# Attention with the key, value and query projections moved to other rounds of a group, and their evictions put beside the next scores

## The chip, the cores and the metric

The kernel runs on one core of a Trainium2 chip. The metric is device time in microseconds (us) of one execution, here the median of 3 runs. PE is TensorE, DVE is VectorE, ACT is ScalarE, POOL is GpSimd and SP is SyncE, which issues most DMAs.

## The reference, cut to what matters

One transformer layer with adaptive normalization, on 4 sequences of 512 tokens with 512 features. The change touches the attention alone.

```python
h = _layernorm(x, axis=-1) * (1 + ca) + sa
q, k, v = (h @ W + b for W, b in ((Wq, bq), (Wk, bk), (Wv, bv)))   # 16 heads of 32
q, k = apply_rope(q), apply_rope(k)
attn = softmax(einsum('bhqd,bhkd->bhqk', q, k) / sqrt(32)) * tril
out = einsum('bhqk,bhkd->bhqd', attn, v)
x = x + ga * (out @ Wo + bo)
...
x = x + gb * ffn(_layernorm(x, axis=-1) * (1 + cb) + sb)
```

The mask is applied after the softmax, so each row's maximum and sum go over all 512 keys.

## The kernel before

The program has three stages that follow each other: attention (`stage_attention`, lines 137 to 853), the output projection, and the feed-forward part. Only the first is changed. It works through 4 batches `b` of 4 groups `g`, 16 groups `m` in all, and a group is 4 heads (128 columns of the projections). A group has 4 rounds `q` (0 to 3, as the code counts them; the words "round 1" to "round 4" in the change's description are these). Round `q` takes 128 queries of the group's 4 heads:

- **Scores** (line 379): 4 matmuls, one for each head, on four strips of PE at once, into banks 0 to 3. They wait for the 4 exponentials of the round before, which read these banks.
- **Row maxima** (line 734): 4 reductions on DVE, one for each bank.
- **Exponentials** (line 543): 4 on ACT, each after its maximum, into `probs`.
- **Transposes** (line 403): `probs` of a head is transposed in `q+1` blocks of 128 on PE, into one of 2 turn banks (4 and 5) that all transposes share in turn. ACT copies the bank out to `probs_t` (line 534, `evac_probs`), and POOL masks the block on the diagonal (line 808). The first two heads of a round are transposed at its end, the last two after the scores of the next round.
- **Sums** (line 394): `probs_t` times the values, for rounds 0 and 1 together (`sums(m, 0)`, in round 3) and for rounds 2 and 3 together (`sums(m, 1)`, in round 1 of the next group).

Beside it run the projections of the next group (line 330): 12 passes each for q, k and v, all into one bank, `pr`, so that each must be evicted by ACT before the next begins (lines 503 and 508). `PROJECT` says which passes run in which round. DVE and POOL then rotate q and k (`rope_swap`, `rope_sin`, `rope_cos`, `rope_add`). The values are transposed back through a turn bank (line 351, evicted at 514), as are the inverses of the row sums (358, 521). In batches 0 to 2 the next batch is normalized: statistics on DVE (607, 612), a power on POOL, `normalize` (619), transposes of 4 blocks in the rounds of `NORM_AT` (344, evicted at 494), and a split into two parts on DVE (`split_norm`, 629 and 631). Once a batch, `mod_rows` runs 4 small matmuls through a turn bank (366, 526) and DVE adds them up (669). POOL also has 16 steps a batch of a butterfly on a weight (`fly`, 823), in the rounds of `FLY_AT`, on data that SP loads and stores.

Every engine works through its own list in order; semaphores tie the lists together. `TURN` numbers the uses of the two turn banks in the order in which PE fills and ACT empties them.

```python
PROJECT = ((("q", 0, 12),), (("k", 0, 5),), (("k", 5, 12), ("v", 0, 4)), (("v", 4, 12),))
NORM_AT = {(1, 0): 0, (1, 3): 1, (2, 0): 2, (2, 3): 3}
```

## Time and profile before

| | us |
|---|---|
| median of 3 runs (1128.78 to 1130.89) | 1130.1 |
| the profiled execution, own time | 1128.64 |
| its span, first to last instruction | 1126.9 |
| first scores of attention | 41.09 |
| first matmul of the output projection | 461.07 |

| | PE | DVE | ACT | POOL |
|---|---|---|---|---|
| busy, share of the span | 91% | 58% | 42% | 27% |

The shares are means over three unlike stages. In the feed-forward part PE is the only busy engine; in attention four engines share the work, and which of them holds up the next round has to be read from a round's own instructions. Matmuls overlap, so their starts tell more than their durations.

### The profile page before, as it was taken

What the parts mean: (1) busy time and instruction counts of PE and PEld (TensorE: products, weight loads), DVE (VectorE), ACT (ScalarE), POOL (GpSimd) and SP (SyncE); (2) the same over time, 40 slices, a digit from 0 to 9 for tenths busy, and PEclk for the clock granted to TensorE, in tenths of its full rate; (3) what the DMA queues carried; (4) which work ended last, traced back from release to release, by engine and by line L of the source; (5) the groups of instructions that cost most, each with busy time, mean ns of one, the idle gap of its engine ahead of it and who ended that gap; (6) DMA issues with size and microseconds to landing.
All of it is one profiled execution on the core that took longest, in us unless ns stands there. A gap on an engine that the chain in (4) does not pass through costs nothing. (4 is left out here: it accounts for less than half of the span.)

```text
span 1126.9 us, 15518 instructions
## 1 busy us (share of the span) xinstructions
PE 1023.4 (91%) x5637; PEld 755.6 (67%) x5637; DVE 654.2 (58%) x1042; ACT 474.6 (42%) x1089; POOL 309.0 (27%) x421
## 2 busy tenths in 40 slices
PE   4688998989888887798589999999999999999997
PEld 2455555655555554676268888888888888888886
DVE  5787778868876676256534444434444444344588
ACT  3478787887878778365421111111111111111100
POOL 1466656655674664263420000000000000000000
PEclk9999999999999998999699999999999999999999
DMA  8101131021102100534041010010100101000042
GB/s 297 64 1 57 48 123 48 10 85 47 48 10 101 41 11 11 222 131 161 1 149 38 19 38 19 1 38 19 38 19 1 56 1 38 19 1 1 1 163 80
DMA packets 29635, 63.57 MB, mean 56 GB/s; under 512 B 1836, under 2 KB 6256, under 8 KB 28024
## 3 DMA queue, kind: packets, MB, share of 16 engines
q1 hardware_dynamic: 26744, 56.27, 14.1%
q10 hardware_dynamic: 2688, 6.29, 1.5%
q8 instruction: 45, 0.74, 0.3%
q14 instruction: 30, 0.25, 0.1%
q0 software_dynamic: 128, 0.03, 0.0%
HBM read 45.80 MB, written 16.79 MB: 56 GB/s over the span
## 5 line engine op out<-in xcount | busy, mean ns | idle before, releaser
L734 DVE TENSOR_REDUCE neg_max<-bank 128x1 f32<-128x512 f32 x256 | 158.9, 682 | 68.0 <-PE bank L379 68.0
L543 ACT ACTIVATE probs<-bank,neg_max 128x512 f32<-128x512 f32 x256 | 175.6, 698 | 13.8 <-DVE neg_max L734 13.7
L1440 ACT ACTIVATE act_f<-bank,ffn_scale 128x512 f32<-128x512 f32 x64 | 44.1, 689 | 324.3 <-PE bank L1389 324.3
L1462 DVE SCALAR_TENSOR_TENSOR act_f<-bank,ffn_scale,act_f 128x512 f32<-128x512 f32 x64 | 48.0, 751 | 228.3 <-PE bank L1389 228.3
L534 ACT ACTIVATE probs_t<-bank 128x128 f32<-128x128 f32 (+3 forms) x256 | 105.7, 442 | 72.4 <-PE bank L403 72.3
L808 POOL TENSOR_SCALAR_AFFINE_SELECT probs_t<-probs_t 128x128 f32<-128x128 f32 x256 | 82.2, 331 | 145.0 <-ACT probs_t L534 143.7
L403 PEld LDWEIGHTS bank<-ident,probs 128*128 128x128 f32 x640 | 72.2, 144 | 69.2 <-issue 55.5
L1481 DVE TENSOR_TENSOR acc<-bank,acc 128x512 f32<-128x512 f32 x112 | 77.2, 690 | 53.6 <-PE bank L1407 53.5
L403 PE MATMUL bank<-ident,probs 128*128 128x128 f32 x640 | 99.7, 287 | 7.3 <-ACT probs_t L534 6.2
L1407 PE MATMUL bank<-wdn_hi,pair_x_hi 128*128 128x512 f32 x256 | 102.8, 401 | 2.2 <-DVE last_y L1506 2.2
L1389 PE MATMUL bank<-h_hi,wug_hi 128*128 128x512 f32 x256 | 101.2, 395 | 1.8 <-DVEq L1450 1.8
L1389 PE MATMUL bank<-h_hi,wug_lo 128*128 128x512 f32 x256 | 100.5, 393 | 0.0
L1389 PE MATMUL bank<-h_lo,wug_hi 128*128 128x512 f32 x256 | 100.3, 392 | 0.0
L1389 PE MATMUL bank<-h_hi,pair_w_hi 128*128 128x512 f32 x256 | 100.2, 392 | 0.0
L1407 PE MATMUL bank<-wdn_lo,pair_x_hi 128*128 128x512 f32 x256 | 100.0, 391 | 0.0
L1407 PE MATMUL bank<-wdn_hi,pair_x_lo 128*128 128x512 f32 x256 | 99.9, 390 | 0.0
L1389 PE MATMUL bank<-h_hi,pair_w_lo 128*128 128x512 f32 x256 | 99.7, 390 | 0.0
L1389 PE MATMUL bank<-h_lo,pair_w_hi 128*128 128x512 f32 x256 | 99.6, 389 | 0.0
L823 POOL TENSOR_TENSOR wdn<-wdn 128x512 f32<-128x512 f32 x64 | 89.1, 1406 | 0.3
L379 PE MATMUL bank<-qk_rot 32*128 32x512 f32 x512 | 75.2, 658 | 8.2 <-ACT probs L543 7.5
L1407 PEld LDWEIGHTS bank<-wdn_hi,pair_x_hi 128*128 128x128 f32 x256 | 48.1, 188 | 13.6 <-DVE last_y L1506 3.8
L1389 PEld LDWEIGHTS bank<-h_hi,wug_hi 128*128 128x128 f32 x256 | 48.5, 189 | 12.1 <-DVEq L1450 2.2
(203 smaller groups left out, 1841.9 us busy)
## 6 DMA issues: line engine op xcount, KB each, us to landing
wdn<-in_L_ffn_W_down SPq DMA_DIRECT2D x4, 1024.0 KB, 4.9
tile_b<-in_L_wmod SPq DMA_DIRECT2D x4, 1024.0 KB, 5.2
attn_d<-attn_out SPq DMA_DIRECT2D x16, 256.0 KB, 2.1
wd_d<-wdn SPq DMA_DIRECT2D x4, 1024.0 KB, 3.8
xs<-in_L_attn_x SPq DMA_DIRECT2D x4, 1024.0 KB, 6.8
x_d<-xs SPq DMA_DIRECT2D x16, 256.0 KB, 3.2
raw_dn<-wd_d SPq DMA_DIRECT2D x8, 512.0 KB, 3.2
raw_ug<-in_L_ffn_W_up SPq DMA_DIRECT2D x8, 512.0 KB, 3.6
```

The costliest lines, as they stand in the source:

```text
L379: ins = nc.tensor.matmul(s_bank[h][:], qk_rot[hs, m % 2, 0, q * P:(q + 1) * P], qk_rot[hs, m % 2, 1, :], start=True, stop=True)
L403: ins = nc.tensor.transpose(out[:, j * P:(j + 1) * P], probs[:, uu % HG, j * P:(j + 1) * P], t["ident"][:])
L534: nc.scalar.activation(probs_t[q // 2][:, h, 0:q + 1, q % 2 * P:(q % 2 + 1) * P], turn_bank[TURN["probs", uu] % 2][:, 0:(q + 1) * P].rearr ...
L543: nc.scalar.activation(probs[:, u % HG, :], s_bank[u % HG][:], ACT.Exp, bias=neg_max[:, m % 2, u:u + 1], accum_out=row_sum[:, m % 2, u:u + ...
L734: nc.vector.tensor_reduce(neg_max[:, m % 2, u:u + 1], s_bank[h][:], AX.X, ALU.max, negate=True).then_inc(s["neg_max_done"], 1)
L808: nc.gpsimd.affine_select(out=v, in_=v, compare_op=ALU.is_ge, fill=0.0, base=0, pattern=[[1, P]], channel_multiplier=-1).then_inc(s["maske ...
L823: nc.gpsimd.tensor_tensor(w[:, ms, op, ns], v[:, ms, 0, ns], v[:, ms, 1, ns], (ALU.add, ALU.subtract)[op]).then_inc(s["butterfly"], 1)
L1389: ins = nc.tensor.matmul(bk[ib % 2][:], w[:, which, kb, ib * P:(ib + 1) * P], h[:, kb, b * T:(b + 1) * T], start=kb == 0 and n == 0, stop= ...
L1407: ins = nc.tensor.matmul(y_bank[tt % 2][:], x[:, half, ib, ts], w[:, ib, :], start=ib == 0 and n == 0, stop=ib == EB - 1 and n == 2)
L1440: nc.scalar.activation(act_f[:, ib % 2, :], g_bank[ib % 2][:], ACT.Silu, scale=fs[:, 1, e * EB + ib:e * EB + ib + 1]).then_inc(s["silu_don ...
L1462: nc.vector.scalar_tensor_tensor(out=f, in0=u_bank[ib % 2][:], scalar=fs[:, 0, e * EB + ib:e * EB + ib + 1], in1=f, op0=ALU.mult, op1=ALU. ...
L1481: nc.vector.tensor_tensor(acc[:, at, :], y_bank[tt % 2][:], acc[:, at, :], ALU.add).then_inc(s["acc_done"], 1)
```

## The change

`PROJECT` now names one projection for a round: k of the next group in rounds 0 and 1, v in round 2, and q of the group after the next in round 3. The first 3 passes of a round stand right behind the transposes that follow the scores, the others behind the round's other transposes. Each result is evicted by ACT in the round after, before that round's exponentials. A round that puts a block other than `probs` through a turn bank is "held": its second head's transposes wait until after the next scores, and the block is evicted in the next round before the exponentials (`evac_turn`). `sums(m, 0)` moves to round 0 of the next group. The values are transposed in round 1 and the inverses in round 2. The blocks of the norm, the statistics, the modulation and the butterfly get other rounds, and SP issues the loads of `wdn` and `x` at other places. Before the first group, q of group 1 is projected too.

```diff
-        PROJECT = ((("q", 0, 12),), (("k", 0, 5),), (("k", 5, 12), ("v", 0, 4)), (("v", 4, 12),))
+        PROJECT = (("k", 1, 0, 9), ("k", 1, 9, 12), ("v", 1, 0, 12), ("q", 2, 0, 12))
-        NORM_AT = {(1, 0): 0, (1, 3): 1, (2, 0): 2, (2, 3): 3}
-        MOD_AT = (0, 3)
+        NORM_AT = {(0, 3): 0, (1, 1): 1, (1, 3): 2, (2, 0): 3}
+        MOD_AT = (0, 1)
...
+        def held(m, q):
+            g = m % G
+            return q in (1, 2) or m // G < B - 1 and (g, q) in NORM_AT or (g, q) == MOD_AT
...
@@ def _(pe), ahead of the loop @@
+            project("q", 1, 0, 3 * KB)
@@ def _(pe), a round @@
                     scores(m, q)
+                    if u0 and held(*divmod(m * NT + q - 1, NT)):
+                        probs_transposes(u0 - 3)
                     if u0:
                         probs_transposes(u0 - 2)
                         probs_transposes(u0 - 1)
+                    if q == 0 and m:
+                        sums(m - 1, 0)
+                    kind, ahead, lo, hi = PROJECT[q]
+                    begun = min(hi, lo + 3)
+                    if m + ahead < M:
+                        project(kind, m + ahead, lo, begun)
+                    if q == 1:
+                        v_transposes(m)
+                    if q == 2 and m:
+                        inv_transposes(m - 1)
...
+                    if m + ahead < M and begun < hi:
+                        project(kind, m + ahead, begun, hi)
...
-                    if q == 3:
-                        sums(m, 0)
                     probs_transposes(u0)
-                    probs_transposes(u0 + 1)
+                    if not held(m, q):
+                        probs_transposes(u0 + 1)
@@ def _(act), a round @@
+                    if late:
+                        evac_turn(*divmod(m * NT + q - 1, NT))
                     if u0:
                         evac_probs(u0 - 4)
+                        if not late:
+                            evac_probs(u0 - 3)
+                    if q == 0 and m < M - 1:
+                        evac_qk(m + 1, 0)
+                    if q == 2 and m < M - 1:
+                        evac_qk(m + 1, 1)
+                    if q == 3 and m < M - 1:
+                        evac_v(m + 1)
+                    if late:
                         evac_probs(u0 - 3)
...
@@ def _(dve), a round @@
-                    if q == 2 and m:
+                    if q == 3 and m:
                         normalize_output(m - 1)
...
+                    if ahead and (g, q) in ((1, 1), (1, 3)):
+                        split_norm(b + 1, q // 2)
+                    if ahead and (g, q) == (2, 1):
+                        split_norm(b + 1, 2)
+                        split_norm(b + 1, 3)
```

How the lists move shows in group 6 (`b` = 1, `g` = 2). PE around the scores of its round 3, before (L379 scores, L403 transposes of `probs`, L330 projection passes):

```order
L330 MATMUL bank<-ht_odd_lo,wk_hi 128x512
L330 MATMUL bank<-ht_odd_hi,wk_lo 128x512
L330 MATMUL bank<-ht_odd_hi,wv_hi 128x512
L330 MATMUL bank<-ht_odd_lo,wv_hi 128x512
L330 MATMUL bank<-ht_odd_hi,wv_lo 128x512
L330 MATMUL bank<-ht_odd_hi,wv_hi 128x512
L403 MATMUL bank<-ident,probs 128x128 x6
L379 MATMUL bank<-qk_rot 128x512 x4
```

The same engine from the scores of its round 2 on, with the change (L397 scores, L421 transposes of `probs`, L348 passes, L376 transposes of the inverses; 8 more passes of v follow, then 3 transposes and the next scores):

```order
L397 MATMUL bank<-qk_rot 128x512 x4
L421 MATMUL bank<-ident,probs 128x128 x6
L348 MATMUL bank<-ht_odd_hi,wv_hi 128x512
L348 MATMUL bank<-ht_odd_lo,wv_hi 128x512
L348 MATMUL bank<-ht_odd_hi,wv_lo 128x512
L376 MATMUL bank<-ident,inv_wide 128x128 x4
L348 MATMUL bank<-ht_odd_hi,wv_hi 128x512
```

The end of k and the start of v in one round are gone; three heads' transposes, not two, now follow the scores, and all 12 passes of v stand in one round.

ACT over round 2, before (L534 evictions of `probs_t`, L543 exponentials, L514 values, L503 k):

```order
L534 ACTIVATE probs_t<-bank 128x2x128 x3
L543 ACTIVATE probs,row_sum<-bank,neg_max 128x512 x2
L534 ACTIVATE probs_t<-bank 128x2x128
L514 ACTIVATE v_sb<-bank 128x512
L543 ACTIVATE probs,row_sum<-bank,neg_max 128x512
L503 ACTIVATE qk_raw<-bank,cols 128x512
L543 ACTIVATE probs,row_sum<-bank,neg_max 128x512
```

ACT over the same round with the change (L562 evictions of `probs_t`, L584 exponentials, L542 values, L531 k):

```order
L542 ACTIVATE v_sb<-bank 128x512
L562 ACTIVATE probs_t<-bank 128x2x128
L531 ACTIVATE qk_raw<-bank,cols 128x512
L562 ACTIVATE probs_t<-bank 128x2x128 x2
L584 ACTIVATE probs,row_sum<-bank,neg_max 128x512 x2
L562 ACTIVATE probs_t<-bank 128x2x128
L584 ACTIVATE probs,row_sum<-bank,neg_max 128x512 x2
```

The evictions of the values and of k have left the run of the four exponentials and stand ahead of it.

DVE in rounds 1 and 2 of that group with the change (L775 maxima, L670 and L672 the split of the norm, L680 and L684 the rotation):

```order
L775 TENSOR_REDUCE neg_max<-bank 128x1 x4
L670 CAST pair_x_hi<-ht_f 128x512
L672 TENSOR_TENSOR pair_x_lo<-ht_f,pair_x_hi 128x512
L670 CAST pair_x_hi<-ht_f 128x512
L672 TENSOR_TENSOR pair_x_lo<-ht_f,pair_x_hi 128x512
L775 TENSOR_REDUCE neg_max<-bank 128x1 x4
L680 STREAM_SHUFFLE qk_swap<-qk_raw 128x512
L684 TENSOR_TENSOR qk_swap<-qk_swap,rope_sin 128x512
```

Before, the two splits stood in rounds 0 and 3, and round 1 had a rotation; now both stand between the maxima of rounds 1 and 2.

## Rows read from the trace of the kernel before

**Rows 1.** Windows: stretches of attention; busy us (xcount) by engine, PEclk, DMA, GB/s.

```profile
41.09:67.26 26.17, 20.41 (x129) 12.10 (x128) 20.01 (x35) 19.20 (x51) 12.15 (x19) 1.00 0.00 1
67.26:143.71 76.45, 68.23 (x509) 43.97 (x509) 59.41 (x87) 61.64 (x164) 49.74 (x75) 1.00 0.12 39
143.71:348.14 204.43, 182.93 (x1361) 116.53 (x1360) 157.69 (x242) 163.55 (x435) 126.19 (x195) 1.00 0.16 58
348.14:398.47 50.33, 45.22 (x338) 28.42 (x337) 31.41 (x51) 39.80 (x108) 27.33 (x48) 1.00 0.14 54
398.47:426.06 27.59, 23.71 (x166) 14.59 (x165) 19.73 (x30) 19.44 (x54) 17.65 (x27) 0.94 0.03 10
426.06:461.04 34.98, 23.34 (x173) 12.83 (x172) 18.52 (x30) 24.86 (x64) 12.98 (x26) 0.80 0.12 46
```

**Rows 2.** Timeline of PE, group 5: start, us, instruction, count, idle before and releaser.

```profile
169.49 1.14 PE L379 MATMUL bank<-qk_rot 32*128 32x512 f32 x8
170.56 1.09 PE L403 MATMUL bank<-ident,probs 128*128 128x128 f32 x8
171.99 0.63 PE L344 MATMUL bank<-ident,tile_a 128*128 128x128 f32 x4 [0.34 <-ACT probs_t L534]
172.38 0.48 PE L330 MATMUL bank<-ht_odd_hi,pair_w_hi 128*128 128x512 f32 x1
...
175.26 0.38 PE L403 MATMUL bank<-ident,probs 128*128 128x128 f32 x2
175.74 1.14 PE L379 MATMUL bank<-qk_rot 32*128 32x512 f32 x8
...
179.31 1.72 PE L394 MATMUL bank<-probs_t,v_sb 128*32 128x256 f32 x32
...
181.55 1.14 PE L379 MATMUL bank<-qk_rot 32*128 32x512 f32 x8
...
187.69 0.50 PE L330 MATMUL bank<-ht_odd_hi,wv_hi 128*128 128x512 f32 x1 [1.80 <-ACT qk_raw L503]
...
189.47 1.14 PE L379 MATMUL bank<-qk_rot 32*128 32x512 f32 x8
```

**Rows 3.** Timeline of ACT, group 5.

```profile
171.25 0.60 ACT L534 ACTIVATE probs_t<-bank 128x512 f32<-128x512 f32 x1 [0.43 <-PE bank L403]
171.75 0.68 ACT L543 ACTIVATE probs<-bank,neg_max 128x512 f32<-128x512 f32 x1
...
172.41 0.69 ACT L543 ACTIVATE probs<-bank,neg_max 128x512 f32<-128x512 f32 x1
...
174.87 0.72 ACT L543 ACTIVATE probs<-bank,neg_max 128x512 f32<-128x512 f32 x1
...
183.09 0.38 ACT L534 ACTIVATE probs_t<-bank 128x256 f32<-128x256 f32 x1 [1.00 <-PE bank L403]
```

**Rows 4.** Timeline of DVE, groups 0 and 5.

```profile
44.70 1.27 DVE L607 BATCH_NORM_STATS2 stats<-tile_a 128x6 f32<-128x512 f32 x2
...
53.60 0.38 DVE L612 BATCH_NORM_AGGREGATE mean_var<-stats 128x2 f32<-128x6 f32 x4 [0.57 <-DVE stats L607]
...
170.70 2.48 DVE L734 TENSOR_REDUCE neg_max<-bank 128x1 f32<-128x512 f32 x4 [0.91 <-PE bank L379]
...
173.51 0.43 DVE L654 COPY inv_wide<-row_inv 128x512 f32<-128x512 f32 x1 [0.17 <-DVE row_inv L649]
...
179.68 0.75 DVE L639 STREAM_SHUFFLE qk_swap<-qk_raw 128x512 f32<-128x512 f32 x1
180.47 1.40 DVE L643 TENSOR_TENSOR qk_swap<-qk_swap,rope_sin 128x512 f32<-128x512 f32 x1
```

**Rows 5.** Single lines of DVE: ns min/median/max, first and last start.

```profile
L629 DVE CAST pair_x_hi<-ht_f x8: 418/828/1298, 21.5 to 219.9; 128x512 fp32r<-128x512 f32 x8
L631 DVE TENSOR_TENSOR pair_x_lo<-ht_f,pair_x_hi x8: 691/1165/1650, 22.0 to 221.2; 128x512 fp32r<-128x512 f32 x8
L619 DVE TENSOR_SCALAR tile_a<-tile_a,mean_var,rstd x16: 539/544/1525, 11.1 to 270.5; 128x512 f32<-128x512 f32 x16
```

More of the change, by code:

```diff
@@ L208, in stage_attention @@
         M = B * G
-        PROJECT = ((("q", 0, 12),), (("k", 0, 5),), (("k", 5, 12), ("v", 0, 4)), (("v", 4, 12),))
-        NORM_AT = {(1, 0): 0, (1, 3): 1, (2, 0): 2, (2, 3): 3}
-        MOD_AT = (0, 3)
+        PROJECT = (("k", 1, 0, 9), ("k", 1, 9, 12), ("v", 1, 0, 12), ("q", 2, 0, 12))
+        NORM_AT = {(0, 3): 0, (1, 1): 1, (1, 3): 2, (2, 0): 3}
+        MOD_AT = (0, 1)
         FLY_LEVELS, FLY_PIECES = 4, 4
         FLIES = FLY_LEVELS * FLY_PIECES
-        FLY_AT = {(0, 3): (0, 2), (1, 0): (2, 4), (1, 1): (4, 5), (1, 3): (5, 7), (2, 0): (7, 9), (2, 1): (9, 10),
-                  (2, 3): (10, 12), (3, 0): (12, 14), (3, 1): (14, 15), (3, 3): (15, 16)}
+        FLY_TWICE = ((1, 1), (2, 1), (3, 1))
+        FLY_ROUNDS = [(g, q) for g in range(G) for q in range(NT) if (g, q) >= (0, 3)]
+        FLY_AT = {}
+        for at in FLY_ROUNDS:
+            done = sum(len(pieces) for pieces in FLY_AT.values())
+            FLY_AT[at] = range(done, done + 1 + (at in FLY_TWICE))
         def pr_use(kind, m):
             return 3 * m + "qkv".index(kind)
+        def held(m, q):
+            g = m % G
+            return q in (1, 2) or m // G < B - 1 and (g, q) in NORM_AT or (g, q) == MOD_AT
         def turn_uses():
@@ L295, in _ @@
                         s["out_scale_loaded"], 16)
+                if g == 2 and b < B - 1:
+                    load_x(b + 2)
                 if m == M - 2:
@@ L322, in project @@
                 if lo == 0 and m:
-                    pe.wait_ge(s["pr_free"], pr_use(kind, m))
+                    pe.wait_ge(s["pr_free"], pr_use(kind, m) if (kind, m) != ("q", 1) else 1)
                 if lo == 0 and not m:
@@ L437, in _ @@
                     scores(m, q)
+                    if u0 and held(*divmod(m * NT + q - 1, NT)):
+                        probs_transposes(u0 - 3)
                     if u0:
@@ L448, in _ @@
                         mod_rows(b)
-                    if m + 1 < M:
-                        for kind, lo, hi in PROJECT[q]:
-                            project(kind, m + 1, lo, hi)
-                    if q == 1 and m:
-                        sums(m - 1, 1)
-                    if q == 3:
-                        sums(m, 0)
                     probs_transposes(u0)
-                    probs_transposes(u0 + 1)
+                    if not held(m, q):
+                        probs_transposes(u0 + 1)
             probs_transposes(M * U - 2)
@@ L460, in _ @@
             inv_transposes(M - 1)
+            sums(M - 1, 0)
             sums(M - 1, 1)
@@ L536, in evac_probs, with evac_turn @@
                                      ACT.Copy).then_inc(s["turn_free"], 1)
+            def evac_turn(m, q):
+                b, g = divmod(m, G)
+                if b < B - 1 and (g, q) in NORM_AT:
+                    evac_norm(b + 1, NORM_AT[g, q])
+                elif (g, q) == MOD_AT:
+                    evac_mod(b)
+                elif q == 1:
+                    evac_turned_v(m)
+                elif q == 2 and m:
+                    evac_inv(m - 1)
             def exponent(uu):
@@ L559, in _ @@
                     u0 = m * U + q * HG
+                    late = m * NT + q and held(*divmod(m * NT + q - 1, NT))
+                    if late:
+                        evac_turn(*divmod(m * NT + q - 1, NT))
                     if u0:
                         evac_probs(u0 - 4)
+                        if not late:
[7 more added lines that the diff above has]
+                    if late:
                         evac_probs(u0 - 3)
[L563 to L566 removed]
                     if u0:
@@ L844, in _ @@
                         mask(u0 - 1)
-                    if m + 1 < M and q in (1, 2):
-                        rope_cos(m + 1, q - 1)
-                    if b < B - 1 and (g, q) == ((0, 0) if m else (0, 1)):
-                        power(b + 1)
+                    if m == 0 and q == 0:
+                        power(1)
+                    if b < B - 2 and (g, q) == (3, 3):
+                        power(b + 2)
                     if (g, q) in FLY_AT:
-                        for i in range(*FLY_AT[g, q]):
+                        for i in FLY_AT[g, q]:
                             fly(b, i)
```

88 lines of the change are left out of this document (39 added, 49 removed).

## The prediction

> **What bounds the kernel now.** The page's shares mix three stages, so I first read windows over attention [rows 1]: in the 204.43 us of batches 1 and 2 PE is busy 182.93, ACT 163.55, DVE 157.69, and PEclk is 1.00. No engine is full; what counts is which one ends a round last. For that I read the timelines of one group, engine by engine. Group 5 lasts 26.51 us: its rounds start at 169.49, 175.74, 181.55 and 189.47 [rows 2], so they take 6.25, 5.81, 7.92 and 6.53 (to 196.00). The eight groups of batches 1 and 2 take 25.55 on the average [rows 1], so group 5, with two norm blocks and DVE's addition of the modulation, is among the longer ones.
>
> Two loops limit a round. The **ACT loop**: the first maximum is done 1.21 + 0.68 after the scores start (170.70 less 169.49 [rows 2, 4]), ACT starts an exponential every 0.66 (171.75, 172.41), and the next scores start 0.87 after the fourth does (174.87, 175.74 [rows 2, 3]). With the one eviction that stands between them, and nothing else, that is 5.0 (blocks of 128) to 5.6 (blocks of 512). Everything else that ACT does amid the exponentials is paid in full: 0.5 for values, inverses or a norm block, 0.6 for k. The **PE loop**: 1.07 from the scores to the transposes, about 0.12 a transpose (two last 0.38, eight 1.09), 2.88 for 12 passes (172.38 to 175.26), 1.7 for the 32 matmuls of the second sums and so 0.8 for the 16 of the first [rows 2]. Round 2 shows the two tied together: PE stands 1.80 before it may start v, since k's eviction is held up behind three exponentials (the row at 187.69 [rows 2]), and then still has passes and transposes to run.
>
> **The change, round by round.** It takes k, values, inverses and norm blocks out of the exponentials, and v out of the wait for k. In exchange a late round (one behind a held round) has a handover on PE's path: the second head's transposes, ACT's eviction of them, and only then the fourth head's transposes and the projection. Transposes to the start of the eviction take 0.47 for blocks of 256 and 0.69 for 512 (183.09 less 181.55 + 1.07; 171.25 less 170.56), the eviction 0.38 and 0.60, and PE follows 0.14 after it (171.99 less 171.85) [rows 2, 3]. Of these PE has work for about half: some 0.5 a late round is idle, and there are 38 (rounds 2 and 3 of all groups, round 0 of groups 1 and 2 in three batches). Its bounds are 0 and 1.0; I take 0.5, which the rows give.
>
> - *Round 0.* Not late: ACT's loop, with q's eviction in the place that v's had, 5.58 (6.25 less the 0.66 of a norm block). PE needs 1.07 + 0.96 + 0.9 for the first sums + 2.2 for 9 passes + 0.4, or 5.5. Late (`g` = 1): the handover ends at 2.5, then 0.45 + 0.9 + 2.2 + 0.4: 6.45. With the norm block of `g` = 2: 6.8.
> - *Round 1.* PE has 3 passes, values and second sums, 4.8 in all, so ACT's loop sets it: 5.0. With the values back amid the exponentials (`g` = 0 and 1) 5.45, and in `g` = 0 the modulation's matmuls make PE's 5.75. It is 5.81 now, PE's.
> - *Round 2.* Handover to 2.05, then 0.25 + 0.8 for 3 passes + 0.4 inverses + 2.2 + 0.4: 6.1, PE's; ACT's would be 5.2.
> - *Round 3.* Handover to 2.3, then 0.35 + 2.88 + 0.98: 6.5, PE's, with or without a norm block (a held round has four transposes fewer). ACT's would be 5.65.
>
> DVE must be back in time for the next maxima. Round 0: maxima 2.40, inverse 0.84, rotation 0.79 + 1.40 (170.70, 173.51, 179.68, 180.47 [rows 4]): done at 6.65, due at 5.58 + 1.21 = 6.8. In round 1 of `g` = 2 two splits stand in a row. A cast lasts 0.42 to 1.30 and a subtraction 0.69 to 1.65 [rows 5]; the first cast starts before POOL's butterfly, the rest beside it, so 0.5 + 1.65 + 1.25 + 1.2 behind 3.6: 8.2 where 6.2 is due. Two us late turn the ACT loop of the next round into 7.05. The other moves are hidden: masks wait on ACT and are needed a round later by the sums; POOL's power and last butterfly of a batch run into the next round 0, whose rotation is needed three rounds on; SP's loads of `x` and `wdn` land some 5 us after their issue and are needed rounds later. Without that cover each would cost its wait once a batch, up to 5.
>
> A group with `g` = 0 to 3 thus takes 24.0, 24.55, 25.4 and 23.2, a batch 97.1. **The sum** against the windows [rows 1]:
>
> - batches 1 and 2: 2 x 97.1 less 204.43: -10.2;
> - groups 1 to 3: 73.15 less 76.45: -3.3;
> - group 0: q of group 1 ahead of the loop delays the first scores by 2.8; four statistics (1.27 for two) and the aggregate (0.57 + 0.4) all in round 0 [rows 4] put the maxima of round 1 some 3 late; 4.8 + 8.5 + 6.1 + 6.55 + 2.8 less 26.17: +2.6;
> - groups 12 and 13, no norm: 47.1 less 50.33: -3.2;
> - group 14: the gates' chain on DVE now has a rotation (2.0) ahead of it, which round 1 waits for; the other rounds win back 1.5; +0.5;
> - group 15 and the end: no inverses amid the exponentials of round 1 (-0.5, and -0.5 in round 2 for the values), the first sums now at the end (+0.8): -0.3.
>
> That is -13.9, and 1128.64 - 13.9 = 1114.7 for an execution like the profiled one, which is 1.5 below the median of the runs; I forecast 1115.
>
> **A rule that speaks against it.** The rows show that DVE's casts last three times as long in places (0.42 against 1.30), and `normalize` too (0.54 against 1.53) [rows 5]; these places lie beside POOL's work. The Trainium skill (SBUF — State Buffer, section "Who interferes with whom") says why: DVE's copies, casts and scalar operations in their fast modes, and operations with two SBUF inputs, share a port pair with GpSimd, which one instruction holds to its end while the other is blocked. The trace agrees in kind: the longest cast is 0.88 over the shortest. By the rule a butterfly spread over 13 rounds may block DVE in more of them, and the sum would be up to the first rival's 1125 instead of 1114.7.
>
> **The rivals.**
>
> *DVE late in batches.* If every moved operation of DVE runs at its longest, `normalize` in round 1 of `g` = 0 takes 4 x 1.53 = 6.1 and ends 2.75 late, which makes the round after 1.85 longer (PE's slack there takes the rest) and the next 0.3; the two splits take 5.9, 1.4 more than counted [rows 5]. 3.5 a batch, three batches: +10.5, 1125. Against it: `normalize` now meets one short rotation step and two masks, no butterfly. 0.15.
>
> *Slower: the handover twice.* If ACT gets to the second head's block late, because the held block, the first head and q, k or v stand ahead of it, or if PE waits again for a bank further on, a late round has 1.0 idle, not 0.5: 38 x 0.5 = +19, 1134. It decides from 0.37 more a late round on (13.9 / 38). For it: PE now ends rounds 2 and 3, so each wait there is paid. Against: ACT has 0.3 to 0.5 of slack before each, and the next bank is free 0.7 to 1.7 before PE comes to it. 0.08.
>
> *No net gain.* Where a group now has no norm block its round 3 is ACT's 5.65 or less, and 6.5 after; if PE's work of 12 passes in round 3 is 0.3 dearer in each round that PE ends, +12: 1127 to 1131, the same as the median. 0.08. Here too belongs that the change does not do what it says, and the first passes wait for the eviction after all; it ends 1.0 before they are due.
>
> *More.* Splits without a rival on their port (-3) and a handover 0.2 shorter (-8): 1104 and below. 0.05.
>
> **The numbers.** The forecast has 0.64, the rivals 0.15, 0.08, 0.08 and 0.05. Its own bounds are -8 (a shorter handover) and +8 (0.2 more a late round). The range goes from 1104 to 1125, to the first rival's time and to that of the last. A measurement of this kernel can tell about 0.2%, 2.3 us: faster 0.64 + 0.15 + 0.05 = 0.84, the same 0.08, slower 0.08.
>
> **What would show it.** In the profile after: scores every 6.1 in round 2 and 6.5 in round 3, with PE's passes in one run and no wait for k; round 1 at 5.0 where nothing is amid its exponentials; 7 in round 2 of `g` = 2, behind two splits; a first scores at 43.9; PEclk at 1.00 through the batches. I am wrong if rounds 2 and 3 pass 6.6 throughout (handover), if DVE's maxima start later than 1.3 after the scores in most rounds, or if PEclk falls in the loop: in group 14, where DVE stalls the round, it is 0.94 over the group, in group 15 it is 0.80 [rows 1].

## The result, and the profile after

The changed kernel takes 1110.64 us (median of 4 runs, 1109.31 to 1113.3), the kernel before 1130.49 (4 runs on the same chip): ratio 0.982 [0.9801, 0.9839]. The profiled execution took 1113.3, its span is 1111.6, and it is the longest of the four. Its first scores start at 45.02 and the first matmul of the output projection at 442.42, so attention ends 18.65 earlier than before (461.07); what follows lasts 669.2, which is 3.3 more than before.

The windows answer to [rows 1]: busy us (xcount) of PE, PEld, DVE, ACT and POOL, then PEclk, DMA share and GB/s. The stretches are the same groups; the last row of the first six ends shortly before the output projection. The seventh and eighth are passes ahead of the first scores, the ninth is the start of the output projection.

```profile
45.02:70.56 25.54, 20.63 (x113) 12.12 (x113) 18.20 (x36) 19.75 (x51) 11.00 (x18) 0.93 0.00 1
70.56:142.27 71.71, 67.56 (x509) 44.44 (x509) 55.75 (x90) 60.95 (x163) 48.75 (x74) 1.00 0.12 41
142.27:332.48 190.21, 180.30 (x1361) 117.83 (x1360) 142.86 (x239) 162.46 (x435) 125.31 (x195) 1.00 0.18 62
332.48:378.83 46.35, 44.47 (x337) 28.82 (x336) 29.89 (x51) 39.37 (x108) 26.87 (x46) 1.00 0.16 58
378.83:405.90 27.07, 21.00 (x153) 13.00 (x153) 18.43 (x30) 19.27 (x54) 17.02 (x25) 0.94 0.02 7
405.90:441.00 35.10, 26.37 (x188) 14.24 (x188) 18.51 (x30) 24.50 (x63) 12.61 (x26) 0.71 0.11 44
...
36.60:41.95 5.35, 5.29 (x13) 4.15 (x14) 1.49 (x4) 0.00 (x0) 1.14 (x1) 0.50 0.01 3
41.95:45.02 3.07, 3.07 (x14) 2.22 (x12) 0.00 (x0) 0.69 (x1) 0.00 (x0) 0.93 0.00 0
...
442.42:452.42 10.00, 10.00 (x44) 7.71 (x45) 2.17 (x16) 1.56 (x2) 0.00 (x0) 0.69 0.86 314
```

The gain is in the middle: batches 1 and 2 (third row) take 190.21 where they took 204.43. PE's busy time there is nearly the same (180.30 against 182.93), so what went is its idle time, 21.5 before and 9.9 now. At both ends the clock is below full.

PE's timeline of rounds 2 and 3 of group 7 answers to [rows 2]: start, us, instruction, count, idle before and releaser (L397 scores, L421 transposes of `probs`, L348 passes).

```profile
225.08 1.14 PE L397 MATMUL bank<-qk_rot 32*128 32x512 f32 x8 [0.28 <-ACT probs L584]
226.15 0.66 PE L421 MATMUL bank<-ident,probs 128*128 128x128 f32 x4
227.16 0.41 PE L421 MATMUL bank<-ident,probs 128*128 128x128 f32 x2 [0.35 <-ACT probs_t L562]
227.32 0.47 PE L348 MATMUL bank<-pair_x_hi,wv_hi 128*128 128x512 f32 x1
...
231.03 1.14 PE L397 MATMUL bank<-qk_rot 32*128 32x512 f32 x8
232.10 0.87 PE L421 MATMUL bank<-ident,probs 128*128 128x128 f32 x6
233.32 0.52 PE L421 MATMUL bank<-ident,probs 128*128 128x128 f32 x3 [0.34 <-ACT probs_t L562]
...
237.40 1.14 PE L397 MATMUL bank<-qk_rot 32*128 32x512 f32 x8
```

The wait of 1.80 for k in [rows 2] is gone: the first pass of v stands 0.16 behind the transposes. Rounds 2 and 3 take 5.95 and 6.37, and the scores that end them have no idle time ahead of them: PE ends both rounds. The handover stands where it was expected, at 227.16 and 233.32, each time for the eviction of `probs_t`.

ACT over the same round 2 answers to [rows 3] (L542 values, L531 k).

```profile
224.90 0.62 ACT L542 ACTIVATE v_sb<-bank 128x512 f32<-128x512 f32 x1
...
225.64 0.73 ACT L531 ACTIVATE qk_raw<-bank,cols 128x512 f32<-128x512 f32 x1
```

Values and k are evicted while the scores and transposes run; the bank of the passes is free at 226.37, some 1.0 before PE comes to it (225.64 + 0.73, against 227.32).

DVE in rounds 0 and 1 of group 0 (statistics, maxima of round 1) and in rounds 1 and 2 of group 6 (`g` = 2: the two splits, the maxima of round 2) answers to [rows 4]:

```profile
50.00 2.47 DVE L648 BATCH_NORM_STATS2 stats<-tile_a 128x6 f32<-128x512 f32 x4
...
53.23 2.48 DVE L775 TENSOR_REDUCE neg_max<-bank 128x1 f32<-128x512 f32 x4
...
200.20 0.42 DVE L670 CAST pair_x_hi<-ht_f 128x512 fp32r<-128x512 f32 x1
200.65 0.69 DVE L672 TENSOR_TENSOR pair_x_lo<-ht_f,pair_x_hi 128x512 fp32r<-128x512 f32 x1
201.26 1.49 DVE L670 CAST pair_x_hi<-ht_f 128x512 fp32r<-128x512 f32 x1
202.79 1.64 DVE L672 TENSOR_TENSOR pair_x_lo<-ht_f,pair_x_hi 128x512 fp32r<-128x512 f32 x1
204.35 2.47 DVE L775 TENSOR_REDUCE neg_max<-bank 128x1 f32<-128x512 f32 x4
```

POOL at the same time, the two butterflies:

```profile
200.74 3.14 POOL L869 TENSOR_TENSOR wdn<-wdn 128x512 f32<-128x512 f32 x2
```

And DVE's single lines over the whole span, which answer to [rows 5] (L670, L672 and L660 were L629, L631 and L619):

```profile
L670 DVE CAST pair_x_hi<-ht_f x8: 416/421/1494, 21.4 to 201.3; 128x512 fp32r<-128x512 f32 x8
L672 DVE TENSOR_TENSOR pair_x_lo<-ht_f,pair_x_hi x8: 691/693/1641, 21.9 to 202.8; 128x512 fp32r<-128x512 f32 x8
L660 DVE TENSOR_SCALAR tile_a<-tile_a,mean_var,rstd x16: 535/542/840, 11.0 to 248.0; 128x512 f32<-128x512 f32 x16
```

In group 0 the maxima of round 1 start 3.27 after their scores (49.96), 2.1 late, behind four statistics. In group 6 the first split takes its shortest time, the second runs beside the butterfly and takes 3.13 for 1.11; the maxima then start 2.51 after their scores (201.84), 1.3 late. `normalize` no longer meets POOL's long work: its longest is 0.84, where it was 1.53.

Round 1 of group 6 (196.59 to 201.84, 5.25) is late too, since its round 0 holds a norm block. PE has one wait in it, the handover, and ends it:

```profile
198.45 0.30 PE L421 MATMUL bank<-ident,probs 128*128 128x128 f32 x1 [0.35 <-ACT probs_t L562]
```

### The profile page after: what moved, and what is told of

It is laid out like the page before. It is cut to its first block, busy times and chain, and to the rows that moved or that the text cites. A ratio compares the mean times of both kernels' runs of the same rounds, so it can differ in the third digit from the quotient of the medians.

```text
span 1111.6 us, 15515 instructions
## 1 busy us (share of the span) xinstructions
PE 1026.9 (92%) x5637; PEld 763.5 (69%) x5637; DVE 631.4 (57%) x1042; ACT 473.2 (43%) x1089; POOL 304.7 (27%) x421
## 4 chain that ended last, share of the span: by engine, by line
PE 48%; DVE 1%; DMA 1%; issue 0%; SPq 0%; DVEq 0%
PE bank L1435 31%; PE bank L1453 15%; PE bank L908 1%; DMA raw_ug<-in_L_ffn_W_gate 1%; PE bank L916 1%; PE bank L913 1%; DVE last_y L1552 0%; DVE acc L1556 0%; DVE acc L1538 0%; DVE act_f L1508 0%; DVE acc L1541 0%; SPq L1397 0%; DVE pair_x_hi L1514 0%; SPq L1400 0%; DVEq L1555 0%
## 5 line engine op out<-in xcount | busy, mean ns | idle before, releaser
L775 DVE TENSOR_REDUCE neg_max<-bank 128x1 f32<-128x512 f32 x256 | 158.9, 683 | 99.5 <-PE bank L397 99.5
L584 ACT ACTIVATE probs<-bank,neg_max 128x512 f32<-128x512 f32 x256 | 175.2, 702 | 11.7 <-DVE neg_max L775 11.5
L421 PEld LDWEIGHTS bank<-ident,probs 128*128 128x128 f32 x640 | 73.2, 145 | 94.5 <-issue 75.5
L562 ACT ACTIVATE probs_t<-bank 128x128 f32<-128x128 f32 (+3 forms) x256 | 106.7, 443 | 52.3 <-PE bank L421 51.5
L421 PE MATMUL bank<-ident,probs 128*128 128x128 f32 x640 | 107.8, 289 | 22.2 <-ACT probs_t L562 20.8
L869 POOL TENSOR_TENSOR wdn<-wdn 128x512 f32<-128x512 f32 x64 | 86.3, 1354 | 0.3
L397 PE MATMUL bank<-qk_rot 32*128 32x512 f32 x512 | 75.0, 656 | 8.1 <-ACT probs L584 7.2
```

Source lines behind the costliest of these rows:

```text
L397: ins = nc.tensor.matmul(s_bank[h][:], qk_rot[hs, m % 2, 0, q * P:(q + 1) * P], qk_rot[hs, m % 2, 1, :], start=True, stop=True)
L421: ins = nc.tensor.transpose(out[:, j * P:(j + 1) * P], probs[:, uu % HG, j * P:(j + 1) * P], t["ident"][:])
L562: nc.scalar.activation(probs_t[q // 2][:, h, 0:q + 1, q % 2 * P:(q % 2 + 1) * P], turn_bank[TURN["probs", uu] % 2][:, 0:(q + 1) * P].rearr ...
L584: nc.scalar.activation(probs[:, u % HG, :], s_bank[u % HG][:], ACT.Exp, bias=neg_max[:, m % 2, u:u + 1], accum_out=row_sum[:, m % 2, u:u + ...
L775: nc.vector.tensor_reduce(neg_max[:, m % 2, u:u + 1], s_bank[h][:], AX.X, ALU.max, negate=True).then_inc(s["neg_max_done"], 1)
L869: nc.gpsimd.tensor_tensor(w[:, ms, op, ns], v[:, ms, 0, ns], v[:, ms, 1, ns], (ALU.add, ALU.subtract)[op]).then_inc(s["butterfly"], 1)
```

## The experiments

The theory: each round's length is set either by ACT's loop or by PE's, and the gain is what left them; what still costs is the handover in late rounds, DVE behind the splits, the gates in group 14, and the ends. The rivals: that the moved evictions matter little, and that the clock or DVE decides. Round lengths are from one start of the scores to the next. The first four edits are on the changed kernel (and are timed beside 1130.08 for the kernel before).

**The handover filled.** In a late round PE's first passes, and in round 0 the first sums, go ahead of the fourth head's transposes.

```diff
-                    if u0 and held(*divmod(m * NT + q - 1, NT)):
+                    late = u0 and held(*divmod(m * NT + q - 1, NT))
+                    if late:
                         probs_transposes(u0 - 3)
...
+                    if u0 and not late:
                         probs_transposes(u0 - 1)
...
                         project(kind, m + ahead, lo, begun)
+                    if late:
+                        probs_transposes(u0 - 1)
```

> The changed kernel, but in a late round the first 3 passes (in round 0 the sums too) stand ahead of the fourth head's transposes, so that PE has work during the handover. Theory (PE ends rounds 2 and 3 and the late round 0, and some 0.5 us of each is idle in the handover): round 2 from 5.97 to 5.5, round 3 from 6.41 to 5.95, round 0 of groups 5 and 6 from 6.36 and 6.69 to 5.9 and 6.2; 38 rounds, about -15 us, 1095. Rival (ACT's list of evictions and exponentials ends these rounds, PE's gap costs nothing): no round changes by over 0.1, 1110.

Measured: 1098.45, ratio 0.9723 [0.9704, 0.9742], 12.2 less than the change alone. PE behind the scores of rounds 2 and 3 of group 7, in this kernel:

```profile
219.86 0.66 PE L421 MATMUL bank<-ident,probs 128*128 128x128 f32 x4
220.27 0.47 PE L348 MATMUL bank<-pair_x_hi,wv_hi 128*128 128x512 f32 x1
...
225.28 0.87 PE L421 MATMUL bank<-ident,probs 128*128 128x128 f32 x6
225.91 0.48 PE L348 MATMUL bank<-pair_x_hi,pair_w_hi 128*128 128x512 f32 x1
```

Four transposes pass in 0.41 and six in 0.63, with no wait behind them; in the change alone the next instruction came 1.01 and 1.22 after them. So the handover stood PE still for 0.6, and rounds 2 and 3 are shorter by 0.52 and 0.54 (5.97 to 5.45, 6.41 to 5.87); over groups 1 to 13 the two profiles differ by 13.2. Late rounds 0 went only to 6.30: there ACT's loop ends the round next, and its eviction of the fourth head comes 0.25 later than in the next experiment, where the round takes 6.07. Round 2 of `g` = 2 went up, 6.34 to 6.66: DVE is no earlier, and round 1 ahead of it is shorter (5.25 to 4.94, since its handover is filled too).

**The first sums back in round 3.**

```diff
-                    if q == 0 and m:
-                        sums(m - 1, 0)
...
+                    if q == 3:
+                        sums(m, 0)
...
-            sums(M - 1, 0)
```

> The changed kernel with the first sums of a group back in round 3 of their own group, as they were before. Theory (PE ends round 3, ACT ends the round 0 that is not late): round 3 from 6.41 to 7.25 in all groups, the late round 0 from 6.36 to 5.6, the other round 0 stays at 5.58; 16 x 0.85 - 6 x 0.75 = +9 us, 1120. Rival (ACT ends round 3; the move of the sums was of no account): round 3 stays within 0.2, 1111.

Measured: 1121.2, ratio 0.9925 [0.9898, 0.9952], 10.6 more than the change. Round 3 went from 6.41 to 7.34, late rounds 0 from 6.36 and 6.68 to 6.07, and the others stayed at 5.58. In round 3 the sums are paid in full, 0.93; in round 0 they are free where ACT's loop ends it. The 5.6 that was expected of the late round 0 missed that ACT starts its first exponential there 2.74 after the scores, not 2.26.

**k's eviction back amid the exponentials** of round 2.

```diff
-                    if q == 2 and m < M - 1:
-                        evac_qk(m + 1, 1)
...
                     exponent(u0 + 2)
+                    if q == 2 and m < M - 1:
+                        evac_qk(m + 1, 1)
                     exponent(u0 + 3)
```

> The changed kernel with k's eviction alone put back between the third and the fourth exponential of round 2, as it was before. Theory (the gain of round 2 is that PE need not wait for this eviction): PE waits to about 5.0 us after the scores before it may start v, then has 12 passes, the inverses and three transposes: round 2 from 5.97 to about 9, 15 groups, +45 us, 1155. Rival (what counts is only ACT's own time amid the exponentials, 0.66): round 2 at most 0.2 longer, since ACT's loop there has 0.7 of slack, 1113.

Measured (2 executions): 1185.84, ratio 1.0499 [1.0468, 1.053], 75 more than the change and slower than before. Round 2 takes 10.4 in most groups, 11.4 to 11.8 in three, and over 12 behind the splits. PE in one with 10.4:

```profile
266.55 0.50 PE L348 MATMUL bank<-pair_x_hi,wv_hi 128*128 128x512 f32 x1 [2.63 <-ACT qk_raw L531]
...
268.44 0.63 PE L348 MATMUL bank<-pair_x_lo,wv_hi 128*128 128x512 f32 x1
268.87 0.63 PE L348 MATMUL bank<-pair_x_hi,wv_lo 128*128 128x512 f32 x1
```

All 12 passes of v now stand behind k, and the wait of 2.63 stops PE. 1.3 after PE has begun again the passes run 0.43 apart, not 0.23, which is the lower of the two clock levels (0.43 apart is also their distance in the seventh window above, at PEclk 0.50); seven of them at 0.2 more are 1.4 a round, which the expectation did not have. The early eviction is the part that the rest of the change hangs on.

**The values' eviction amid the exponentials** of every round 1.

```diff
-                elif q == 1:
-                    evac_turned_v(m)
...
-                    if q == 1 and ((g, q) in NORM_AT and b < B - 1 or (g, q) == MOD_AT):
+                    if q == 1:
                         evac_turned_v(m)
```

> The changed kernel with the values' eviction amid the exponentials of round 1 in every group, not only where a norm block or the modulation needs the turn bank. Theory (ACT's list of exponentials ends round 1): round 1 of groups 3, 7, 11 and 13 from 4.94 to 5.43, of groups 2, 6 and 10 from 5.25 to 5.45, round 2 unchanged at 5.97 (PE ends it); about +3 us, 1114. Rival (PE or DVE ends round 1): unchanged, 1110.6.

Measured: 1115.8, ratio 0.9875 [0.9853, 0.9896], 5 more than the change. Each round 1 of 4.94 became 5.43 (four of them ahead of group 14, 2.0 in all). The round of `g` = 2 went from 5.25 to 5.43, and its round 2 gave the same back, 6.34 to 6.16: DVE ends there, whoever waits. Group 14 gives 1.3 more (round 1 0.5 longer, round 2 0.8). That is all of the 3.1 by which the two profiled executions differ; the other 2 between the medians lie in executions that no trace shows.

The next four edits are on the kernel with the handover filled (1098.45), timed beside 1130.7 for the kernel before.

**The gates apart.** DVE's chain of five operations leaves round 0 of group 14: two go to round 1 of group 13, three to its round 3.

```diff
-                    if not ahead and (g, q) == (2, 0):
-                        gates()
+                    if not ahead and (g, q) in ((1, 1), (1, 3)):
+                        gates(q // 2)
...
```

> e1_refill with the gates' five operations out of round 0 of group 14: two of them in round 1 of group 13, three in its round 3, where DVE has room. Theory (round 1 of group 14 waits for DVE behind a rotation and the gates' chain, and PE's clock falls in round 2 because PE then stands): round 1 of group 14 from 8.65 to 5.0, its round 2 from 8.35 to 5.5 with PEclk 1.00, group 13 unchanged; -6.5 us against 1098.4, 1092. Rival (the clock falls there for another reason, as the work thins out): round 1 falls to 5.0 and round 2 stays over 7; -3.6, 1095.

Measured: 1092.47, ratio 0.9659 [0.964, 0.9678], 6.0 less. PE's timeline around the end of round 1 of group 14, first in the change:

```profile
391.81 0.41 PE L421 MATMUL bank<-ident,probs 128*128 128x128 f32 x2 [3.09 <-ACT probs_t L562]
393.06 1.26 PE L397 MATMUL bank<-qk_rot 32*128 32x512 f32 x8 [0.84 <-ACT probs L584]
...
396.38 0.63 PE L348 MATMUL bank<-ht_odd_lo,wv_hi 128*128 128x512 f32 x1
396.81 0.63 PE L348 MATMUL bank<-ht_odd_hi,wv_lo 128*128 128x512 f32 x1
```

And in this kernel, from the scores of round 1 on:

```profile
370.08 1.14 PE L397 MATMUL bank<-qk_rot 32*128 32x512 f32 x8
...
375.02 1.14 PE L397 MATMUL bank<-qk_rot 32*128 32x512 f32 x8 [0.27 <-ACT probs L588]
...
376.50 0.48 PE L348 MATMUL bank<-ht_odd_hi,wv_hi 128*128 128x512 f32 x1
```

In the change round 1 takes 8.65 and the first passes of v behind its stall run at the lower level (0.43 apart); with the gates spread it is 4.94, and the next round 5.44, which was 7.20 in the change and 8.35 in the kernel that this one is built on (7.68 to 8.39 in the other three built on it), with the passes 0.23 to 0.32 apart. PEclk over group 14 is 1.00, where it was 0.94 and 0.88, so the rival, that it falls there anyway, is out. Group 13, which took the work, is as long as it was.

**No butterfly beside the splits.** POOL's two butterflies of round 1 of `g` = 2 go to rounds 0 and 2 of `g` = 3.

```diff
-        FLY_TWICE = ((1, 1), (2, 1), (3, 1))
-        FLY_ROUNDS = [(g, q) for g in range(G) for q in range(NT) if (g, q) >= (0, 3)]
+        FLY_TWICE = ((1, 1), (3, 0), (3, 1), (3, 2))
+        FLY_ROUNDS = [(g, q) for g in range(G) for q in range(NT) if (g, q) >= (0, 3) and (g, q) != (2, 1)]
```

> e1_refill with POOL's two butterflies of round 1 of g = 2 moved to g = 3, so that DVE's two splits there have only masks and a rotation step beside them. Theory (the splits last long because POOL works beside them, and end late for the maxima of round 2): both casts 0.42 and both subtractions 0.69, the maxima of round 2 no longer late, round 2 of groups 2, 6 and 10 from 6.66 to 5.5; -3.5 us, 1095. Rival (casts and subtractions last long by themselves there, or round 2 is ended by PE): the second cast stays at 1.49 or round 2 at 6.4 or more; 1098.

Measured: 1094.21, ratio 0.9685 [0.9663, 0.9706], 4.2 less. DVE's second split in that round of group 6, and the maxima of round 2:

```profile
190.88 0.42 DVE L674 CAST pair_x_hi<-ht_f 128x512 fp32r<-128x512 f32 x1
191.33 0.69 DVE L676 TENSOR_TENSOR pair_x_lo<-ht_f,pair_x_hi 128x512 fp32r<-128x512 f32 x1
192.35 2.48 DVE L779 TENSOR_REDUCE neg_max<-bank 128x1 f32<-128x512 f32 x4 [0.33 <-PE bank L397]
```

The same operations on the same data take 0.42 and 0.69 and DVE waits for the scores again; round 2 goes from 6.66 to 5.43, three times. Nothing on DVE was moved, so the 2.0 that the second split took too long came from POOL's work beside it. These rounds give 3.7 in all. In this execution the start and group 0, which the edit does not touch, are 3.3 shorter as well; the next edit shows why that is no gain of it.

**The start.** q of group 1 goes from ahead of the loop into round 0 of group 0, k of group 1 whole into round 1 (with the evictions and rotations that follow from it).

```diff
-            project("q", 1, 0, 3 * KB)
...
-                    kind, ahead, lo, hi = PROJECT[q]
+                    kind, ahead, lo, hi = PROJECT[q] if m or q > 1 else (("q", 1, 0, 12), ("k", 1, 0, 12))[q]
```

> e1_refill with q of group 1 projected in round 0 of group 0 behind its scores and k of group 1 whole in round 1, instead of q ahead of the loop; the rotation of this q one round later. Theory (q ahead of the loop delays everything by its 12 passes, 2.8 to 3.9 us by the clock; rounds 0 and 1 of group 0 have room for them): first scores at 42.0 or before, where they were at 44.4 to 45.1, group 0 from 25.9 to about 25, so -3 us, 1095. Rival (PE has no room there): group 0 longer by the 2.8 that the start gains; 1098.

Measured: 1091.76, ratio 0.9656 [0.964, 0.9671], 6.7 less, over twice the 3 expected. The first scores start at 41.97, and group 0 takes [4.94, 6.01, 5.34, 5.86], 22.15 where it took 25.88. The passes are free in round 0, as expected; what was not counted is that rounds 1 and 2 shorten too (8.23 to 6.01, 6.86 to 5.34). Not all of this is the edit's. The kernel that it is built on ends group 0 at 70.24, and the three others built on that one, with the same start, end it at 69.52 (gates), 66.94 (butterfly) and 69.59 (the next edit); here it ends at 64.12. PEclk over group 0 is 0.87, 0.93, 1.00 and 0.93 in these four, and 1.00 here. At the same 1.00, beside the kernel without the butterfly, the edit is worth 2.8, as expected: 1.5 at the start, 1.5 in round 1, nothing in round 2. The rest is the clock, which was also up once without the edit. It is 1.00 in all four kernels that have the edit; that PE's 12 passes in round 0 keep it up fits this, but no run tells it from the later rotation on DVE.

**PE kept busy in group 15.** It has no next projections; each of its rounds gets 9 more passes into the bank `pr`, whose result nothing reads.

```diff
+                    if m == M - 1:
+                        if q == 0:
+                            pe.wait_ge(s["pr_free"], pr_use("v", m) + 1)
+                        for i in range(9):
+                            nc.tensor.matmul(pr[:], w_hi[1][:, i % KB, 0:P], ht[1][0][:, i % KB, :],
+                                             start=True, stop=True)
```

> e1_refill with 9 more projection passes in each round of group 15, whose results nobody reads (they go to bank 6, which is free then), so that PE has as much work there as in the other groups. Theory (PE's clock falls in group 15 because PE stands between the rounds, and the output projection starts at the low clock): PEclk 1.00 instead of 0.70 to 0.85 from group 15 on, its sums and transposes at full clock, the first passes of the output projection 0.39 long instead of 0.63; -4 us, 1094. Rival (the rounds there are ended by ACT and DVE, which also split the output weights; the clock costs nothing): the clock rises, the time stays within 1 us of 1098, or rises with the passes.

Measured: 1094.47, ratio 0.9678 [0.966, 0.9695], 4.0 less. Windows over rounds 0 to 2 of group 15 and over what is behind them up to the output projection, first with the handover filled alone:

```profile
393.54:411.23 17.69, 12.65 (x103) 6.13 (x103) 11.53 (x18) 14.86 (x42) 8.77 (x17) 0.86 0.02 7
411.23:428.80 17.57, 12.08 (x85) 7.27 (x85) 7.09 (x12) 9.70 (x22) 3.90 (x10) 0.65 0.23 91
```

And with the passes added:

```profile
392.16:409.81 17.65, 16.75 (x130) 10.53 (x131) 11.45 (x18) 14.92 (x42) 8.78 (x17) 1.00 0.02 7
409.81:425.16 15.35, 9.57 (x95) 6.45 (x95) 7.00 (x12) 9.37 (x22) 3.81 (x10) 0.98 0.26 104
```

The clock stays at its upper level, and over the whole kernel the mean clock is 0.979 to 0.980 in all four executions, where it is 0.968 to 0.972 in the four with the handover filled alone. Of the 4.0 the place itself shows 2.3: from the first scores of group 15 to the output projection 35.3 becomes 33.0, all of it behind the last scores (round 1 grows by 1.0 with its passes, round 2 shrinks by as much). 1.4 lies ahead of group 15, where the two kernels do the same, and is no effect of the edit.

**All together**, the five edits in one kernel.

> All the edits that gained, in one kernel: the first passes (in round 0 the sums) ahead of the fourth head's transposes in a late round, the gates spread over rounds 1 and 3 of group 13, POOL's butterflies out of round 1 of g=2, q of group 1 in round 0 of group 0, and the extra unread passes in group 15. If each term is its own place on the path, the gains add: 1098.4 - 6.0 - 4.2 - 6.7 - 4.0 = 1077.5, with the first scores at 42.0, group 14 at [5.6, 4.9, 5.4, 5.6], round 2 of g=2 at 5.4 and PEclk 1.00 from group 14 to the output projection. Rival: terms overlap, above all that a group 14 without a stall already leaves PEclk higher in group 15, so the extra passes are worth less there or even cost their own time: 1080 to 1083.

Measured: 1080.64 (1078.65 to 1082.41), ratio 0.9563 [0.9541, 0.9585]. Against the handover filled alone the profiled execution shows: start and group 0 6.3 less, round 2 of `g` = 2 3.7 less in all, group 14 6.6 less, group 15 up to the projection 0.8 less, and behind it 2.1 less: 19.5 of the 20.9 hoped for, and 17.8 between the medians. The first three add (the start with the clock's part in it); group 15 gave 0.8 and not 2.3, since its round 2 takes 6.34, where it took 5.34 with the extra passes alone. DVE's splits of the output weight in its rounds 0 and 1:

```profile
382.86 2.29 DVE L822 TENSOR_TENSOR pair_w_lo<-wo_raw,pair_w_hi 128x512 fp32r<-128x512 f32 x2 [1.62 <-ACT pair_w_hi L638]
...
389.29 2.41 DVE L822 TENSOR_TENSOR pair_w_lo<-wo_raw,pair_w_hi 128x512 fp32r<-128x512 f32 x2 [1.74 <-ACT pair_w_hi L638]
```

Two such operations take 1.29 undisturbed; here they took 2.29 and 2.41. In round 1 the doubled butterfly is the change's own (2.27 there too); in round 0 it is one that had been moved out of `g` = 2, and now met another step of DVE. So the time lies in the rival's range, but not for the rival's reason: with the gates spread alone PEclk in group 15 was hardly higher (0.90 over rounds 0 to 2 and 0.69 behind them, for 0.86 and 0.65). Two kernels more, with all edits but the butterflies elsewhere. First the doubled one of round 0 in round 3, then all three of `g` = 3 in `g` = 1 and 2.

```diff
-        FLY_TWICE = ((1, 1), (3, 0), (3, 1), (3, 2))
+        FLY_TWICE = ((1, 1), (3, 1), (3, 2), (3, 3))
```

> The kernel with all edits, but the doubled butterfly of round 0 of g=3 goes to round 3. Theory: round 2 of group 15 is 1.0 longer in the kernel with all edits (6.34) than with the extra passes alone (5.34), because DVE's split of the output weight runs beside POOL's doubled butterfly in round 0 (2.29 for two operations, 1.29 where POOL had one) and all that follows is a us late. With one butterfly in round 0 it is 1.3 again, round 2 of group 15 about 5.3, and the time 1.0 less than the kernel with all edits, 1079.6; nothing else moves. Rival: round 1 alone, where the butterfly stays doubled, sets it: round 2 stays at 6.3, 1080.6.

```diff
-        FLY_TWICE = ((1, 1), (3, 0), (3, 1), (3, 2))
+        FLY_TWICE = ((1, 1), (1, 2), (1, 3), (2, 2))
```

> The kernel with all edits, but the three doubled butterflies of g=3 go to rounds 2 and 3 of g=1 and round 2 of g=2. Theory of the shared port: in group 15 DVE's splits of the output weight meet at most one butterfly in each of rounds 0 and 1, so they take 1.3 to 1.6 for two and not 2.3 to 2.4, round 2 of group 15 takes 5.3, the time is 1.0 to 1.5 less than with all edits, 1079.1 to 1079.6. Rival: DVE's rotations in rounds 2 and 3 of g=1 and 2 slow down beside the added butterflies and end a round: 0.3 a batch and round or more, 1081.5 and above.

Measured: 1081.57 (1077.35 to 1082.33), ratio 0.9556 [0.9531, 0.9582], and 1079.35 (1078.38 to 1081.08), ratio 0.9549 [0.9527, 0.9572]. The first of the two rows, in the second kernel; the other is 1.29 there too:

```profile
382.83 1.29 DVE L822 TENSOR_TENSOR pair_w_lo<-wo_raw,pair_w_hi 128x512 fp32r<-128x512 f32 x2 [1.62 <-ACT pair_w_hi L638]
```

In both kernels round 2 of group 15 is 5.34 again, and nothing else in the rounds moved by over 0.15; in the first, where round 0 alone was relieved, that was enough. So the theory held in the place. The time fell by 1.3 in the second, and the intervals of the three overlap. In the first it did not fall: in its profiled execution (1082.22) the clock drops behind the last scores, in the second (1078.38) it does not, as the windows behind the last scores show, of the first:

```profile
395.40:411.20 15.80, 11.70 (x90) 7.33 (x86) 8.38 (x12) 8.77 (x21) 6.63 (x11) 0.78 0.21 85
```

And of the second:

```profile
395.40:411.20 15.80, 10.08 (x94) 7.34 (x91) 6.36 (x12) 8.34 (x20) 3.59 (x9) 0.96 0.27 105
```

The last scores start at 394.56 and 394.40, the output projection at 413.57 and 409.70. These 3.9 are all of the difference of the two executions. One of the two edits acts there: the first kernel doubles the butterfly of round 3, in group 15 too, and DVE's split of the loaded attention output runs beside it. That split, first in this kernel, then in the second:

```profile
401.51 2.28 DVE L828 TENSOR_TENSOR pair_x_lo<-tile_a,pair_x_hi 128x512 fp32r<-128x512 f32 x2 [1.37 <-ACT pair_x_hi L643]
```

```profile
400.91 1.29 DVE L828 TENSOR_TENSOR pair_x_lo<-tile_a,pair_x_hi 128x512 fp32r<-128x512 f32 x2 [1.87 <-ACT pair_x_hi L643]
```

The last sums start 11.17 after the last scores and not 9.59, and then take 4.48 at the lower level, not 2.37. So the place of the butterfly may have cost again what it gave; that it also made the clock fall is not shown. Another execution of the first kernel took 1077.35 at a mean clock of 0.987, where the profiled one has 0.980, and in the kernel with all edits PE stood still for 1.84 at the place where it stood for 1.86 in this one, and PEclk stayed at 1.00 up to the output projection. The second is the best version of the study, 2.8% below the change, 4.5% below the kernel before.

## Why the prediction was right

1115 was forecast within 1104 to 1125, and 1110.64 came out. By rounds, averages over batches 1 and 2:

| round | forecast | measured |
|---|---|---|
| 0, not late; late with `g` = 1; with `g` = 2 | 5.58; 6.45; 6.8 | 5.58; 6.35; 6.68 |
| 1, `g` = 0 to 3 | 5.75, 5.45, 5.0, 5.0 | 5.45, 5.43, 5.24, 4.94 |
| 2; behind the two splits | 6.1; 7.05 | 5.97; 6.34 |
| 3 | 6.5 | 6.40 |

- **Batches 1 and 2:** -14.2, forecast -10.2. The mechanism held in every kind of round but one; the largest error is the round behind the two splits, 0.7 a batch too long. The price of the splits was nearly right (4.24 against 4.6), but DVE's lateness was taken as 2.0 and is 1.3. A third of this difference is that round 1 of `g` = 2 takes 5.25 and not 5.0, and there the mechanism was missed: the sum had ACT's loop, but the round has a handover and PE ends it. So 41 rounds are late, not 38; with the handover filled this one takes 4.94. The other 0.05 to 0.3 a round are PE's loop, rounded up.
- **ACT's loop:** 5.58 for round 0 is a measured length, and it came out. The terms listed for it give less (1.89 + 3 x 0.66 + 0.87, and 0.5 for the eviction: 5.24), since ACT starts the first exponential 2.26 after the scores (171.75 less 169.49 [rows 2, 3]), not 1.89.
- **The handover:** taken as 0.5 in 38 rounds; PE stood still for 0.6, and taking it out gave 0.53 in rounds 2 and 3. The rival "handover twice" is out: there is one wait in a late round, and the bank of the passes is free in time.
- **Groups 1 to 3 and 12 to 13:** -4.7 and -4.0 (forecast -3.3 and -3.2), by the same rounds.
- **Start and group 0:** +3.3, forecast +2.6. q ahead of the loop delays the first scores by 3.9, not 2.8. Its 12 passes take 3.07 (eighth window, at 0.93), which the sum had at full speed. The other 0.9 lie in the passes of v ahead of them, which both kernels have: here they run at 0.50 to their end (seventh window), in the profile before the last five are at full speed. That the change lengthens these is not shown: the eight kernels of this study with this start have their first scores between 43.45 and 45.10. Group 0 itself is 0.6 shorter than before, where 0.2 was forecast; its round 1 took 7.98 for 8.5, with DVE 2.1 late and not 3.
- **Group 14:** -0.5, forecast +0.5. Round 1 waits for the gates as said, and the other rounds won more back.
- **Group 15 up to the output projection:** +1.5, forecast -0.3. PEclk over the sixth window is 0.71 where [rows 1] had 0.80: the forecast left the clock as it was.
- **Behind attention:** +3.3 in the profiled execution, not in the sum. PEclk is 0.69 over the first 10 us of the output projection, where it was 1.00 before; 31% of 10 us is 3.1. The other three executions are 1.4 to 4.0 shorter than the profiled one, at a mean clock of 0.971 to 0.978 for 0.970; where they differ no trace shows. The same window in the profile before:

```profile
461.07:471.07 10.00, 10.00 (x57) 8.05 (x58) 2.18 (x16) 1.95 (x3) 0.00 (x0) 1.00 0.87 317
```

- **DVE late in batches** (the first rival) came in one place of two: the second split runs at its longest, `normalize` does not. The Trainium skill (SBUF — State Buffer, section "Who interferes with whom") has DVE and GpSimd lock each other out of a shared port pair; the trace agrees, and the run without a butterfly beside the splits shows it, 1.49 and 1.64 back to 0.42 and 0.69. The rule named the danger rightly; in the batches it reached the path in one round and not in all (the rotation's product in round 0 of group 6 took 1.65 beside a butterfly, for 0.69 in group 4, and held nothing up).
- **No net gain** is out: round 3 is dearer where it was cheapest, in `g` = 3 (group 7: 5.53 before, 6.37 now), but round 2 gives back 1.28 there (7.23 to 5.95).

In attention the gain is 4.8 larger than the sum: 6.2 from rounds priced too high (batches, groups 1 to 3, 12 and 13) and 1.0 from group 14, less 2.5 that the start and group 15 cost beyond the forecast. The step that was mis-sized most is the round length of PE's loop with DVE's lateness; the step that was missing is the clock at the two ends of attention.

For the profiled execution the sum gave 1114.7, and 1113.3 came out. That this is so near is luck: the 4.8 too little in attention and the 3.3 behind it, which the sum did not have, nearly cancel. By the 1.5 between the profiled execution and the median before, the sum gives 1116.2 for the median, 5.6 above the measured one.

What each part of the change is worth shows in the runs that undo one: the first sums in round 0 10.6, the early eviction of k 75 (with the passes of v all behind it, and the clock), the values 5. They don't add up to the gain: each was undone alone, in an order that rests on the others.

## What to carry to other kernels

When engines work through fixed lists, move an eviction ahead of the engine's own long run if another engine stands behind it, and then fill the wait that the new order leaves with work that does not wait for the same bank: the second step was worth 12.2 here, after the first had given 19.9. Put a long elementwise step of DVE where POOL has none, and spread a chain that comes once over rounds with room. After such a change read the clock at the ends of the stage too, since group 15 and what follows it gave 4.8 back here in the profiled execution.

## What was not expected of the hardware

- A stall is dearer than its length. Behind a wait of 2.63 PE ran at the lower clock level for seven passes (1.4 us), behind 3.09 in group 14 too; behind the 1.80 in [rows 2] PEclk was 1.00 over the batches [rows 1]. Yet behind waits of 1.84 and 1.86 at the same place of the last round, in two kernels that differ in POOL's order alone, it stayed up in one and fell in the other. Why one wait lowers the clock and another does not is left open.
- Work that nobody reads paid for itself: 9 passes a round in group 15 kept the clock up through its rounds, and the stretch was 2.3 shorter than without. Behind the last of them the clock still fell in one kernel.
- POOL's butterfly slows DVE in other places than the splits of the norm too: in group 15 two operations on two SBUF inputs went from 1.29 to 2.29 beside two butterflies (1.3 each), and back when these left.
